# Gated cross attention with a quantised LoRA feed-forward: weights at another byte offset, LoRA products on row tiles, weight steps and end slots in another order

## The chip, the cores and the metric

The kernel runs on one core of a Trainium2 chip. The metric is the device time of one execution in microseconds. The kernel before takes 456.16 us (median of 3 runs, 455.67 to 456.28). The core has a matrix engine (TensorE, PE in the rows), which loads one operand as weights (PEld) and streams the other; VectorE (DVE), ScalarE (ACT) and GpSimd (POOL) for all other arithmetic; SyncE (SP) issues DMAs. Operands lie in SBUF, 128 partitions of which each tile takes a run of bytes; TensorE writes PSUM, eight banks of 2 KB per partition.

## The reference

The inputs are 32 batches of 128 tokens of width 128 (`x`, and `ctx` of the same shape), all in fp32. What is computed:

```python
def layernorm(x): m = mean(x); v = var(x); return (x - m) / sqrt(v + 1e-5)

# cross attention, 16 heads of 64, causal, with a mask over keys
q, k, v = layernorm(x) @ Wq, ctx @ Wk, ctx @ Wv
dots = q_h @ k_h.T / 8, masked where mask or key > query
x = x + tanh(g_xattn) * (concat_h(softmax(dots) @ v_h) @ Wo + bo)

# feed-forward; fake_quant rounds a weight to 8 bits with one scale, max|w| / 127
lin(x, W, b, A, B) = x @ fake_quant(W).T + b + 2 * (x @ A.T) @ B.T     # A, B: LoRA of rank 16
h = gelu(lin(layernorm(x), W_fc, b_fc, A_fc, B_fc))                    # 128 -> 512
x = x + tanh(g_ffn) * lin(h, W_proj, b_proj, A_proj, B_proj)           # 512 -> 128
```

## The kernel before

**Stages.** The batches go through a pipeline of 34 "slots", b = 0 to 33. In slot b TensorE computes the scores of batch b (16 heads), transposes the probabilities of batch b-1 and multiplies them by its values (attend), projects the heads of batch b-2 with Wo, and makes half of the Q, K and V projections of the next pair of batches. Slots 0 and 1 are written out, slots 2 to 13 are three rounds of a hardware loop with four slots in its body, and the slots from 14 on are written out again. Slots 31 to 33 mix into the feed-forward, which then runs over 8 groups of 4 batches: x transposed (turn_x), three products with W1 (ups), gelu, products with W2 (downs).

**Arithmetic.** The Q, K, V and first feed-forward products are made of three single-pass matmuls each (`split3`, L779 to L781): high part by high part, low by high and high by low, where GpSimd, ScalarE and VectorE make the rounded high part and the remainder ("lo"). Scores (L825), transposes (L840), attend (L858), Wo (L870) and downs (L1031) are plain fp32 matmuls. Heads are 64 wide, so a score matmul uses 64 rows, and two heads lie in the two halves of the rows.

**One slot by engine.** VectorE: copies the heads out of PSUM (L539), takes the masked scores with their row minima (mask_max, L518, four groups of four heads), inverts the row sums (L526), copies two of four transposed probabilities (L532) and the values (L491), adds the result to x (L545). ScalarE: exponentials with row sums (L373), the other two copies (L382), copies of Q and K (L367). GpSimd: multiplies the probabilities by the inverse sums (normalise, L249, 128x512 each), splits inputs (L258, L261), and takes reciprocal roots as a power (L238, L316). Each engine runs its own written order of instructions; semaphores stand for the data and the buffers. There is no planner: what runs in which slot is written by hand as tables of slot numbers (`filler`, `fillers`).

**Preparing the feed-forward weights.** In slots 14 to 17 the largest |w| of both matrices is found, in slots 18 to 23 each is quantised in three steps (`quantise`, one a slot). The LoRA product B A is made on TensorE in slots 24 and 25 (`lora_ba`, L978 and L981) into bank O1 and added by VectorE (`add_lora`, L690); attend of the same slot writes O1 too and waits for that addition at its fifth step (`filler_read`). ScalarE rounds W1 in slot 26, GpSimd makes the remainder in slot 27 (L327) and multiplies W2 by the gate in 28 (L332). Statistics of the first three groups (`group_stats`, `group_rstd`, `group_norm`, `group_resid`) are done between slots 27 and 32, and `turned_lo` (L721) makes the remainder of the transposed inputs in 31 and 32.

**SBUF.** Inputs, their split parts (tT_hi, tT_lo), Q, K, V, probabilities and heads begin at multiples of 128 bytes. So do Wq, Wk, Wv and Wo; 640 bytes of small tiles lie ahead of them. The feed-forward weights begin 32 bytes past a multiple of 128. The four LoRA factors are tiles of 16 partitions.

Of the kernel before, what the change touches and what calls it, by code (L numbers as in the profile page):

```python
# [57 lines left out]
def build(nc, x, xc, mask, g_xattn, g_ffn, Wq, Wk, Wv, Wo, bo, W_fc, b_fc, A_fc, B_fc, W_proj,  # L58
          b_proj, A_proj, B_proj, out):
    st = ExitStack()  # L60
    with st:
# [3 lines left out]
        def sem(name):  # L65
# [33 lines left out]
        gates = sb("gates", [P, 2])  # L99
# [5 lines left out]
        W2T = sb("W2T", [P, CHUNKS, P])  # L105
        bfc = sb("bfc", [P, CHUNKS])
        Afc = sb("Afc", [RANK, P])
        Apr = sb("Apr", [RANK, FF])
        BfcT = sb("BfcT", [RANK, FF])
        BprT = sb("BprT", [RANK, P])  # L110
        wabs = sb("wabs", [P, 2])
        wmax = sb("wmax", [2, 1])
        wrow = sb("wrow", [2, P])
        wscale = sb("wscale", [P, 4])

# [9 lines left out]
            for n in ("A0", "A1", "A2", "A3", "T0", "T1", "O0", "O1"))  # L125
# [3 lines left out]
        FIRST_V, CENTRED = (T0, O0), (A0, A1)  # L129
        TURN_X = (O1, O1, O1, O0, O1, O0, O1, O0)  # L130

        (ld_wq0, ld_wq1, ld_wk0, ld_wk1, ld_x0, ld_x1, ld_xc0, ld_xc1, ld_xc2, ld_xc3, ld_mask0, ld_mask, ld_wv0,
         ld_wv1, ld_wo, ld_bias, ld_gate, ld_ffn, ld_lora) = (sem(n) for n in (
             "ld_wq0", "ld_wq1", "ld_wk0", "ld_wk1", "ld_x0", "ld_x1", "ld_xc0", "ld_xc1", "ld_xc2", "ld_xc3",
             "ld_mask0", "ld_mask", "ld_wv0", "ld_wv1", "ld_wo", "ld_bias", "ld_gate", "ld_ffn",
             "ld_lora"))

        (ident_set, consts_set, w_hi, wq_lo, wk_lo0, wk_lo1, wv_hi, wv_lo, gates_ready, wo_ready,
         gbias_ready, lora_ready, wprep, wmax_turned, w1_hi_ready,
         w12_ready) = (sem(n) for n in (  # L140
             "ident_set", "consts_set", "w_hi", "wq_lo", "wk_lo0", "wk_lo1", "wv_hi", "wv_lo",
             "gates_ready", "wo_ready", "gbias_ready", "lora_ready",
# [33 lines left out]
        def _(sp):  # L176
# [24 lines left out]
            sp.dma_start(Afc[:, :], A_fc).then_inc(ld_lora, 16)  # L201
            sp.dma_start(Apr[:, :], A_proj).then_inc(ld_lora, 16)
            sp.dma_start(BfcT[:, :], B_fc).then_inc(ld_lora, 16)
            sp.dma_start(BprT[:, :], B_proj).then_inc(ld_lora, 16)
            sp.dma_start(bfc[:, :], b_fc).then_inc(ld_lora, 16)
# [13 lines left out]
        def _(pool):  # L219
# [44 lines left out]
            def slot(i, c):  # L264
# [3 lines left out]
                if ahead:  # L268
                    pair_rstd(i, c // 2 + 1)
                if isinstance(i, int) and 4 * i + c == 1:  # L270
# [64 lines left out]
            for b in range(LAST + LEAD, BATCHES + 1):  # L335
                slot(LOOPS, b - LAST)
                if b == 27:
                    weight_1_lo()
                if b == 28:
                    weight_2()  # L340
                if b in (27, 29, 31):
                    group_rstd((b - 27) // 2)
                if b in (28, 30, 32):
                    group_resid((b - 28) // 2)
# [5 lines left out]
        def _(act):  # L350
# [34 lines left out]
            def second_copies():  # L385
                for j in range(2):
                    act.wait_ge(qk_done, FEATS + j + 1)
                    act.activation(qk[:, 1, j], A[j][:, :].rearrange("p (a t) -> p a t", a=2),
                                   ACT.Copy).then_inc(qk_out, 2)
# [7 lines left out]
            def slot(i, c, filler=None):  # L397
# [19 lines left out]
                if first:  # L417
                    second_copies()
                elif not second:
                    jobs(i, c, (0, 1))  # L420
# [11 lines left out]
            for j in range(0, FEATS, 2):  # L432
                act.wait_ge(qk_done, j + 1)
                act.activation(qk[:, 0, j], FIRST_BANKS[j][:, :].rearrange("p (a t) -> p a t", a=2),
                               ACT.Copy).then_inc(qk_out, 2)
                if j == 2:
                    weights_hi(Wv_hi, Wv_raw, 0, ld_wv0).then_inc(wv_hi, 1)
                    weights_hi(Wv_hi, Wv_raw, 1, ld_wv1).then_inc(wv_hi, 1)
# [9 lines left out]
            def weight_1_hi():  # L448
                act.wait_ge(wprep, 13)
# [13 lines left out]
            fillers = {26: weight_1_hi, 31: lambda: turned_hi(0), 32: lambda: turned_hi(1)}  # L463
            for b in range(LAST + LEAD, BATCHES + 1):
                slot(LOOPS, b - LAST, fillers.get(b))
            act.wait_ge(ld_lora, 80)
# [7 lines left out]
        def _(dve):  # L474
# [77 lines left out]
            def first_slot():  # L552

                mask_max(0, 0, 1)
# [4 lines left out]
                inverse(0, 0, 1)  # L559
                second_copy(2)  # L560
# [5 lines left out]
            def slot(i, c, filler=None):  # L566
# [26 lines left out]
                soon = not pair_there(i, c, 1)  # L593
                if there(i, c):
# [3 lines left out]
                    inverse(i, c, 1)  # L598
                if filler:
# [5 lines left out]
                if there(i, c) and not soon:  # L605
# [25 lines left out]
            wq_split(1)  # L631
            first_qk_copy(1)
            first_qk_copy(3)
            dve.wait_ge(ld_x0, 16)
            pair_stats(0, 0)
# [4 lines left out]
            first_qk_copy(5)  # L640
# [26 lines left out]
            def quantise(n, step):  # L667

                w, k = Wt[:, n, :], 6 + 3 * n + step
# [17 lines left out]
            def add_lora(n):  # L687
                dve.wait_ge(wprep, 12)
                dve.wait_ge(lora_ready, n + 1)
# [406 lines left out]
```

## Time and profile before

| | |
|---|---|
| median of 3 runs | 456.16 us (455.67 to 456.28) |
| profiled execution | 455.38 us, span 453.4 us |
| TensorE busy | 444.5 us, 98% of the span |
| VectorE, ScalarE, GpSimd busy | 349.0, 325.0, 209.2 us |
| a regular slot | 11.82 us |

The profile is one execution. Its page gives busy time per engine, a strip of the span in 40 slices, the chain of waits that ended last, and the costliest groups of instructions. A timeline lists instructions (or runs of equal ones) with start, duration, engine, source line, output and inputs; a bracket at the end of a line is the idle time just before it on its engine and the instruction whose end it waited for. A matmul in fp32 shows as two records, and its duration holds the latency of the pipeline: the distance between starts is what counts in a row of matmuls. A table of windows gives the busy time of each engine in stretches of the span. A slot is read here from the start of its score matmuls to that of the next ones.

### The profile page before, as it was taken

What the parts mean: (1) busy time and instruction counts of PE and PEld (TensorE: products, weight loads), DVE (VectorE), ACT (ScalarE), POOL (GpSimd) and SP (SyncE); (2) the same over time, 40 slices, a digit from 0 to 9 for tenths busy, and PEclk for the clock granted to TensorE, in tenths of its full rate; (3) what the DMA queues carried; (4) which work ended last, traced back from release to release, by engine and by line L of the source; (5) the groups of instructions that cost most, each with busy time, mean ns of one, the idle gap of its engine ahead of it and who ended that gap; (6) DMA issues with size and microseconds to landing.
All of it is one profiled execution on the core that took longest, in us unless ns stands there. A gap on an engine that the chain in (4) does not pass through costs nothing.

```text
span 453.4 us, 13327 instructions
## 1 busy us (share of the span) xinstructions
PE 444.5 (98%) x4448; PEld 407.1 (90%) x4448; DVE 349.0 (77%) x1635; ACT 325.0 (72%) x1260; POOL 209.2 (46%) x223
## 2 busy tenths in 40 slices
PE   8989999999999999999999999999999999999997
PEld 7869999999999999999999999989998888899897
DVE  4888787878878787888788888887888889745541
ACT  5788777777777777777777888876787777645531
POOL 2665453535453545453536363543547554413420
PEclk9999999999999999999999999999999999999999
DMA  7950000000000000000000000000000000001102
GB/s 228 406 222 2 2 3 1 0 0 0 0 0 0 0 0 1 1 1 2 2 2 1 2 2 1 2 2 2 1 3 2 1 3 1 2 0 48 38 32 72
DMA packets 4643, 12.40 MB, mean 27 GB/s; under 512 B 944, under 2 KB 1616, under 8 KB 4336
## 3 DMA queue, kind: packets, MB, share of 16 engines
q1 hardware_dynamic: 4016, 10.57, 6.1%
q10 hardware_dynamic: 576, 1.18, 0.7%
q8 instruction: 28, 0.46, 0.4%
q14 instruction: 23, 0.19, 0.1%
HBM read 9.65 MB, written 2.10 MB: 26 GB/s over the span
## 4 chain that ended last, share of the span: by engine, by line
PE 89%; DVE 6%; POOL 2%; DMA 1%; issue 1%; ACT 0%; SPq 0%; DVEq 0%; ACTq 0%; POOLq 0%
PE A L825 13%; PE T L840 12%; PE O L858 12%; PE O L870 12%; PE A L779 11%; PE A L781 11%; PE A L780 10%; PE T L1031 6%; DVE prob L518 2%; DMA prob<-in_L_xattn_Wk 1%; DVE v L491 1%; POOL prob L249 1%; PE O L1000 1%; DVE xn L713 0%; ACT prob L373 0%
## 5 line engine op out<-in xcount | busy, mean ns | idle before, releaser
L249 POOL TENSOR_TENSOR prob<-prob,invsum 128x512 f32<-128x512 f32 x128 | 133.8, 1050 | 184.8 <-DVE invsum L526 184.8
L373 ACT ACTIVATE prob<-prob,rowmin 128x128 f32<-128x128 f32 x512 | 198.0, 393 | 0.2 <-DVE rowmin L518 0.2
L518 DVE CUSTOM_DVE_ANT_0 prob<-A,bias,rstd 128x128 f32<-128x128 f32 x512 | 144.0, 348 | 19.1 <-PE A L825 18.2
L373 ACT ACTIVATION_READ_ACCUMULATOR prob<-prob,rowmin 128x1 f32 x512 | 98.7, 193 | 0.0
L382 ACT ACTIVATE probT<-T 128x512 f32<-128x512 f32 x64 | 37.7, 589 | 83.7 <-PE T L840 83.7
L840 PE MATMUL T<-ident,prob 128*128 128x128 f32 x512 | 69.3, 277 | 2.0 <-POOL prob L249 1.5
L825 PE MATMUL A<-qk 64*128 64x128 f32 x1024 | 66.0, 278 | 1.2 <-DVE v L491 0.7
L858 PEld LDWEIGHTS O<-probT,v 128*64 128x64 f32 x1024 | 55.2, 137 | 12.4 <-issue 11.7
L825 PEld LDWEIGHTS A<-qk 64*128 64x128 f32 x1024 | 59.8, 188 | 7.1 <-issue 5.3
L367 ACT ACTIVATE qk<-A 128x512 f32<-128x512 f32 x116 | 62.7, 585 | 3.3 <-PE A L781 2.6
L858 PE MATMUL O<-probT,v 128*64 128x128 f32 x1024 | 63.2, 276 | 0.4 <-DVE tT_lo L721 0.4
L840 PEld LDWEIGHTS T<-ident,prob 128*128 128x128 f32 x512 | 56.3, 141 | 8.0 <-POOL prob L249 3.2
L870 PE MATMUL O<-Wo_sb,headT 128*128 128x128 f32 x512 | 62.9, 275 | 0.0
L870 PEld LDWEIGHTS O<-Wo_sb,headT 128*128 128x128 f32 x512 | 60.0, 192 | 0.1
L491 DVE COPY v<-A 128x512 f32<-128x512 f32 x62 | 42.5, 687 | 17.9 <-PE A L781 17.2
L539 DVE COPY headT<-O 128x512 f32<-128x512 f32 x64 | 43.7, 689 | 13.8 <-PE O L858 13.8
L532 DVE COPY probT<-T 128x512 f32<-128x512 f32 x64 | 43.1, 673 | 2.0 <-PE T L840 2.0
L518 DVE DVE_READ_ACCUMULATOR2_ANT rowmin<- 128x1 f32 x512 | 43.2, 84 | 0.0
L460 ACT ACTIVATE v<-A,bfc 128x512 f32<-128x512 f32 x32 | 21.7, 688 | 22.3 <-PE A L781 22.1
L779 PE MATMUL A<-tT_hi,Wq_hi 128*128 128x256 f32 x120 | 36.5, 304 | 0.4
L781 PE MATMUL A<-tT_hi,Wk_lo 128*128 128x256 f32 x120 | 34.0, 283 | 0.0
L779 PE MATMUL A<-tT_hi,Wk_hi 128*128 128x256 f32 x120 | 33.9, 282 | 0.0
(155 smaller groups left out, 706.7 us busy)
## 6 DMA issues: line engine op xcount, KB each, us to landing
XC<-in_xc SPq DMA_DIRECT2D x1, 3072.0 KB, 20.0
out<-X SPq DMA_DIRECT2D x7, 256.0 KB, 2.0
X<-in_x SPq DMA_DIRECT2D x1, 1664.0 KB, 13.2
XC<-in_xc SPq DMA_DIRECT2D x2, 256.0 KB, 6.0
XC<-in_xc SPq DMA_DIRECT2D x1, 512.0 KB, 9.0
Wo_sb<-in_L_xattn_Wo SPq DMA_DIRECT2D x1, 512.0 KB, 9.7
maskb<-in_mask_BxS_bf SPq DMA_DIRECT2D x1, 448.0 KB, 20.0
X<-in_x ACTq DMA_DIRECT2D x1, 384.0 KB, 6.5
```

The lines of the kernel that those rows point to most:

```text
L249: pool.tensor_tensor(pr, pr, invsum[:, c % 2, 4 * g:4 * g + 4].unsqueeze(2) .to_broadcast([P, 4, P]), ALU.mult).then_inc(prob_done, 1)
L367: act.activation(qk[:, c % 2, j], bank[:, :].rearrange("p (a t) -> p a t", a=2), ACT.Copy).then_inc(qk_out, 1)
L373: e = act.activation(prob[:, c % 2, h, :], prob[:, c % 2, h, :], ACT.Exp, bias=rowmin[:, c % 2, h:h + 1], scale=-1.0, accum_out=rowsum[:, ...
L491: dve.tensor_copy(v[:, c % 2, w // 2, 512 * (w % 2):512 * (w % 2) + 512], bank[:, :])\
L518: m = dve.tensor_tensor_reduce(prob[:, c % 2, h, :], A[g][:, n * P:n * P + P], bias[:, c % 2, :], rstd[:, k:k + 1], FMAX, ALU.add, ALU.min ...
L779: pe.matmul(dst, w_hi, m_hi, start=True, stop=False)
L780: pe.matmul(dst, w_hi, m_lo, start=False, stop=False)
L781: return pe.matmul(dst, w_lo, m_hi, start=False, stop=True)
L825: m = pe.matmul(A[2 * (j // 4) + e][:, j % 4 * P:j % 4 * P + P], qk[rows, par, j, 0, q], qk[rows, par, j, 1, q], start=True, stop=True)
L840: t = pe.transpose(T[g % 2][:, n * P:n * P + P], prob[:, c % 2, 4 * g + n, :], ident[:, :])
L858: m = pe.matmul(O[j // 4][DH * e:DH * e + DH, j % 4 * P:j % 4 * P + P], v[:, par, r, col:col + DH], probT[:, place(j, e), :], start=True, ...
L870: m = pe.matmul(O0[:, 0:P], headT[:, j * P:j * P + P], Wo_sb[:, j, :], start=(j == 0), stop=(j == FEATS - 1))
```

## The change

**Layout.** Only `meanvar` and `rstd` (64 bytes) stay ahead of the weights, the other small tiles go behind them. All projection and feed-forward weights now begin 64 bytes past a multiple of 128; the inputs stay at 0. The LoRA factors come as one zero-padded array of 128 partitions (rows 0 to 15 and 64 to 79 hold the two halves), laid out ahead of the launch, in one DMA in place of four.

**LoRA products.** They move to slots 21 and 28, right behind the scores, as four matmuls of 64 rows by 128 columns in two row tiles, into 256 columns each of O0 and O1. VectorE adds them with two instructions of 256 columns. Attend of the slot waits for that at its first matmul. What TensorE has in order before, from the scores of slot 24:

```order
L825 MATMUL A<-qk 128x128 x16
L840 MATMUL T<-ident,prob 128x128 x8
L870 MATMUL O<-Wo_sb,headT 128x128 x8
L978 MATMUL O<-BfcT,Afc 128x512
L840 MATMUL T<-ident,prob 128x128 x8
```

and now, from the scores of slot 21:

```order
L839 MATMUL A<-qk 128x128 x16
L903 MATMUL O<-factors 128x128 x4
L854 MATMUL T<-ident,prob 128x128 x8
L886 MATMUL O<-Wo_sb,headT 128x128 x8
L854 MATMUL T<-ident,prob 128x128 x8
```

The product stands ahead of both pairs of transposes, next to matmuls of its own shape.

**Weight steps and statistics.** The tables of slots change: `quantise` of W1 in 18, 19, 20 and of W2 in 22, 24, 26; LoRA in 21 and 28; W1's rounding on ScalarE in 22 (was 26), its remainder on GpSimd in 24 (was 27); W2 by the gate in 29 (was 28); `group_stats` 23, 27, 31 (27, 29, 31), `group_rstd` 24, 28, 31 (27, 29, 31), `group_norm` 25, 29, 32 (28, 30, 32), `group_resid` 26, 30, 32 (28, 30, 32). GpSimd before, at the end of slot 27 and in slot 28:

```order
L261 TENSOR_TENSOR tT_lo<-XC,tT_hi 128x512
L327 TENSOR_TENSOR W_lo<-Wt,W_hi 128x512
L316 TENSOR_TENSOR f_rstds<-f_meanvar,power 128x4
L249 TENSOR_TENSOR prob<-prob,invsum 128x512 x4
L332 TENSOR_TENSOR W2T<-Wt,gates 128x512
```

and now, at the end of slot 24 (the first normalise row holds one of slot 23 and three of slot 24, the second is the last of slot 24, which stands in slot 25):

```order
L249 TENSOR_TENSOR prob<-prob,invsum 128x512 x4
L319 TENSOR_TENSOR f_rstds<-f_meanvar,power 128x4
L330 TENSOR_TENSOR W_lo<-Wt,W_hi 128x512
L249 TENSOR_TENSOR prob<-prob,invsum 128x512
L238 TENSOR_TENSOR rstd<-meanvar,power 128x2
```

Root and remainder stand ahead of one normalise only, behind an even slot.

**First and last slots.** On TensorE half of the first scores goes ahead of two K projections. On VectorE the statistics of pair 0 go ahead of two copies, the copy of feature 5 goes to ScalarE, one copy of pair 1 comes from there; in slot 1 the inverse of batch 0's last group goes ahead of the second group of masks, the statistics of pair 1 behind the second inverse, and the second copy of values ahead of the gating of Wo. On GpSimd the root of pair 1 goes behind two normalisations. From slot 30 on the inverse goes ahead of the second masks and `turned_lo` ahead of the copies of values. VectorE before, from the last masks of slot 31 (b = 31) to the copies of heads of slot 32:

```order
L526 RECIPROCAL invsum<-rowsum 128x4
L532 COPY probT<-T 128x512
L545 TENSOR_TENSOR X<-O,X 128x128
L491 COPY v<-A 128x512 x2
L526 RECIPROCAL invsum<-rowsum 128x4
L721 TENSOR_TENSOR tT_lo<-O,tT_hi 128x512
L697 BN_STATS stats<-X 128x6 x4
L702 BN_AGGR f_meanvar<-stats 128x2 x4
L705 TENSOR_SCALAR f_meanvar<-f_meanvar 128x4
L526 RECIPROCAL invsum<-rowsum 128x4
L539 COPY headT<-O 128x512 x2
```

and now:

```order
L533 RECIPROCAL invsum<-rowsum 128x4
L539 COPY probT<-T 128x512
L552 TENSOR_TENSOR X<-O,X 128x128
L737 TENSOR_TENSOR tT_lo<-O,tT_hi 128x512
L498 COPY v<-A 128x512 x2
L533 RECIPROCAL invsum<-rowsum 128x4
L713 BN_STATS stats<-X 128x6 x4
L718 BN_AGGR f_meanvar<-stats 128x2 x4
L721 TENSOR_SCALAR f_meanvar<-f_meanvar 128x4
L533 RECIPROCAL invsum<-rowsum 128x4
L546 COPY headT<-O 128x512 x2
```

The remainder goes ahead of the two copies; the statistics stay where they are.

```diff
...
-        rowmin = sb("rowmin", [P, 2, HEADS])
-        rowsum = sb("rowsum", [P, 2, HEADS])
-        invsum = sb("invsum", [P, 2, HEADS])
-        stats = sb("stats", [P, 4, 6])
         meanvar = sb("meanvar", [P, 4, 2])
         rstd = sb("rstd", [P, 4])
-        power = sb("power", [P, 4])
-        f_meanvar = sb("f_meanvar", [P, 4, 2])
-        f_rstds = sb("f_rstds", [P, 4])
         Wq_hi = sb("Wq_hi", [P, INNER], F32R)
...
+        factors = sb("factors", [P, 2 * P + FF])
+        wrow = sb("wrow", [2, P])
+        rowmin = sb("rowmin", [P, 2, HEADS])
...
+        LORA, LORA_SLOTS = (O0[:, P:P + FF // 2], O1[:, 0:FF // 2]), (21, 28)
...
                 if there(i, c):
                     for g in range(3):
+                        if g == 2 and second:
+                            pair_rstd(0, 1)
                         normalise(i, c, g)
...
+                if b in (24, 28, 31):
+                    group_rstd((24, 28, 31).index(b))
+                if b in (26, 30, 32):
+                    group_resid((26, 30, 32).index(b))
+                if b == 24:
                     weight_1_lo()
-                if b == 28:
+                if b == 29:
                     weight_2()
...
-            def slot(i, c, filler=None):
+            def slot(i, c, filler=None, early=None):
...
                 if there(i, c):
                     mask_max(i, c, 0)
+
+                soon = not pair_there(i, c, 1)
+                if (second or soon) and there(i, c - 1):
+                    inverse(i, c - 1, 3)
+                if there(i, c):
                     mask_max(i, c, 1)
                 if there(i, c - 1):
-                    inverse(i, c - 1, 3)
-                if second:
-                    pair_stats(0, 1)
-                if there(i, c - 1):
+                    if not (second or soon):
+                        inverse(i, c - 1, 3)
                     probT_copy(i, c - 1, 1)
...
+                if second:
+                    pair_stats(0, 1)
+                    values_copy(0, 1, 1)
                 if filler:
                     filler()
...
+                for r in range(2):
+                    half = Wt[:, n, FF // 2 * r:FF // 2 * (r + 1)]
+                    d = dve.scalar_tensor_tensor(out=half, in0=LORA[r], scalar=LORA_SCALE, in1=half,
+                                                 op0=ALU.mult, op1=ALU.add)
+                d.then_inc(wprep, 1)
...
+                if lora_read:
+                    pe.wait_ge(*lora_read)
                 for j in range(FEATS):
...
+            def lora_ba(n):
+
+                pe.wait_ge(ld_lora, 16)
+                for k in range(2):
+                    cut = slice(k * P, k * P + P)
+                    for r in range(2):
+                        a, b = ((Afc[r], BfcT[r][:, cut]), (Apr[r][:, cut], BprT[r]))[n]
+                        m = pe.matmul(LORA[r][:, cut], a, b, start=True, stop=True)
+                m.then_inc(lora_done, 1)
...
+                if lora:
+                    pe.wait_ge(headT_done, 2 * (4 * i + c - 2) + 2)
+                    lora()
                 if there(i, c - 1):
                     turn_probs(i, c - 1, 0)
...
```

## Rows read from the trace of the kernel before

**Rows 1.** The page: span, and the busy time of each engine

```profile
span 453.4 us, 13327 instructions
PE 444.5 (98%) x4448; PEld 407.1 (90%) x4448; DVE 349.0 (77%) x1635; ACT 325.0 (72%) x1260; POOL 209.2 (46%) x223
```

**Rows 2.** Table of windows: slots 1, 2, 24, 28, 30, 31, 32; columns above

```profile
core 0: us, PE busy (x) PEld busy (x) DVE busy (x) ACT busy (x) POOL busy (x), PEclk, DMA share, GB/s
20.41:33.45 13.04, 11.34 (x111) 9.20 (x110) 11.08 (x53) 11.19 (x48) 8.26 (x10) 1.00 0.64 253
33.45:45.27 11.82, 11.82 (x127) 10.99 (x127) 10.50 (x50) 9.75 (x42) 7.17 (x8) 1.00 0.01 2
294.11:307.13 13.02, 13.02 (x131) 11.31 (x129) 10.44 (x50) 9.50 (x39) 5.79 (x6) 1.00 0.01 2
343.82:356.43 12.61, 12.11 (x129) 11.00 (x127) 10.97 (x53) 9.40 (x39) 8.02 (x9) 1.00 0.01 2
368.24:377.97 9.73, 9.18 (x104) 8.11 (x102) 8.99 (x44) 7.08 (x35) 4.06 (x5) 1.00 0.01 3
377.97:388.96 10.99, 9.85 (x109) 8.53 (x107) 10.69 (x51) 8.08 (x37) 5.67 (x6) 1.00 0.01 1
388.96:397.82 8.86, 8.86 (x82) 7.82 (x80) 5.88 (x18) 5.08 (x8) 4.22 (x4) 1.00 0.01 3
```

**Rows 3.** Timeline of TensorE, slot 24: start us, us, engine, line, operation

```profile
294.11 2.06 PE L825 MATMUL A<-qk 64*128 64x128 f32 x32
...
298.90 1.12 PE L978 MATMUL O<-BfcT,Afc 16*128 16x512 f32 x2
...
305.23 1.97 PE L858 MATMUL O<-probT,v 128*64 128x128 f32 x32
```

**Rows 4.** Timeline of VectorE, slot 24

```profile
303.90 0.66 DVE L690 SCALAR_TENSOR_TENSOR Wt<-O,Wt 128x512 f32<-128x512 f32 x1
```

**Rows 5.** Timeline of GpSimd, slot 25 (first row) and the border of slots 27 and 28

```profile
310.99 1.04 POOL L249 TENSOR_TENSOR prob<-prob,invsum 128x512 f32<-128x512 f32 x1 [4.24 <-DVE invsum L526]
...
346.01 1.28 POOL L327 TENSOR_TENSOR W_lo<-Wt,W_hi 128x512 fp32r<-128x512 f32 x1
347.24 1.02 POOL L316 TENSOR_TENSOR f_rstds<-f_meanvar,power 128x4 f32<-128x4 f32 x1
```

**Rows 6.** Timeline of VectorE and TensorE, slots 30 and 31

```profile
377.03 1.81 DVE L713 TENSOR_SCALAR XC<-X,f_meanvar,f_rstds 128x128 f32<-128x128 f32 x4
...
387.93 1.09 PE L858 MATMUL O<-probT,v 128*64 128x128 f32 x16 [0.42 <-DVE tT_lo L721]
```

**Rows 7.** Timeline of VectorE in slot 1, and TensorE's first row of slot 2

```profile
24.64 0.45 DVE L478 BATCH_NORM_STATS2 stats<-X 128x6 f32<-128x128 f32 x2
...
25.85 0.68 DVE L532 COPY probT<-T 128x512 f32<-128x512 f32 x1
...
32.64 0.18 DVE L526 RECIPROCAL invsum<-rowsum 128x4 f32<-128x4 f32 x1 [1.75 <-ACT prob L373]
...
33.45 2.06 PE L825 MATMUL A<-qk 64*128 64x128 f32 x32 [0.42 <-DVE v L491]
```

**Rows 8.** Timeline of TensorE: projections of slot 12, feed-forward of a late group

```profile
157.35 0.28 PE L780 MATMUL A<-tT_lo,Wq_hi 128*128 128x256 f32 x1
...
158.65 0.39 PE L779 MATMUL A<-Wv_hi,tT_hi 128*128 128x512 f32 x1
...
159.35 0.28 PE L779 MATMUL A<-tT_hi,Wq_hi 128*128 128x256 f32 x1
...
422.94 0.60 PE L1000 MATMUL O<-ident,XC 128*128 128x128 f32 x4
423.38 3.74 PE L1031 MATMUL T<-W2T,v 128*128 128x128 f32 x32
...
427.18 0.40 PE L780 MATMUL A<-tT_lo,W_hi 128*128 128x512 f32 x1
...
429.52 0.40 PE L781 MATMUL A<-tT_hi,W_lo 128*128 128x512 f32 x1
```

More of the change, by code:

```diff
@@ L267, in slot @@
                 ahead = c % 2 == 1 and pair_there(i, c, 1)
-                if ahead:
+                second = isinstance(i, int) and 4 * i + c == 1
+                if ahead and not second:
                     pair_rstd(i, c // 2 + 1)
-                if isinstance(i, int) and 4 * i + c == 1:
+                if second:
                     gate_biases()
@@ L383, in probT_copy, with first_copy, second_copy @@
                                ACT.Copy).then_inc(probT_act, 1)
[L385 to L389, printed above, removed]
+            def first_copy(j):
+                act.wait_ge(qk_done, j + 1)
+                return act.activation(qk[:, 0, j], FIRST_BANKS[j][:, :].rearrange("p (a t) -> p a t", a=2),
+                                      ACT.Copy)
+            def second_copy():
+                act.wait_ge(qk_done, FEATS + 1)
+                act.activation(qk[:, 1, 0], A0[:, :].rearrange("p (a t) -> p a t", a=2), ACT.Copy)\
+                    .then_inc(qk_out, 4)
             def jobs(i, c, some):
@@ L431, in _ @@
             weights_hi(Wk_hi, Wk_raw, 1, ld_wk1).then_inc(w_hi, 1)
[L432 to L438, printed above, removed]
+            first_copy(0).then_inc(qk_out, 2)
+            first_copy(2).then_inc(qk_out, 2)
+            weights_hi(Wv_hi, Wv_raw, 0, ld_wv0).then_inc(wv_hi, 1)
+            weights_hi(Wv_hi, Wv_raw, 1, ld_wv1).then_inc(wv_hi, 1)
+            first_copy(4).then_inc(qk_out, 1)
+            first_copy(5).then_inc(qk_out, 1)
+            first_copy(6).then_inc(qk_out, 2)
             exps(0, 0, 0)
@@ L592, in slot @@
                     add_y(i, c - 2)
-                soon = not pair_there(i, c, 1)
+                if early:
+                    early()
                 if there(i, c):
@@ L598, in slot @@
                     inverse(i, c, 1)
+                if second:
+                    pair_stats(0, 1)
+                    values_copy(0, 1, 1)
                 if filler:
@@ L604, in slot @@
                     inverse(i, c, 2)
-                if there(i, c) and not soon:
+                if there(i, c) and not soon and not second:
                     values_copy(i, c, 1)
@@ L911, in slot @@
                 if there(i, c - 1):
-                    attend(i, c - 1, filler_read.get(4 * i + c) if filler else None)
+                    attend(i, c - 1, filler_read.get(4 * i + c) if filler else None,
+                           lora_read.get(4 * i + c) if lora else None)
             def first_project(W_hi, W_lo, j, at, part=range(3)):
@@ L949, in _ @@
             pe.wait_ge(wk_lo1, 1)
-            for j in range(4, FEATS):
-                if j == 6:
-                    pe.wait_ge(qk_out, 2)
-                if j == 7:
-                    pe.wait_ge(qk0_dve, 1)
+            for j in range(4, 6):
                 first_project(Wk_hi, Wk_lo, j, 2 * P)
@@ L959, in _ @@
             scores(0, 0, range(4))
+            for j in range(6, FEATS):
+                first_project(Wk_hi, Wk_lo, j, 2 * P)
             for j in range(4, FEATS):
@@ L973, in _ @@
                     slot(i, c)
-            def lora_ba(n):
-                pe.wait_ge(ld_lora, 80)
-                if n == 0:
-                    m = pe.matmul(O1[:, :], Afc[:, :], BfcT[:, :], start=True, stop=True)
-                else:
-                    for c in range(CHUNKS):
-                        m = pe.matmul(O1[:, c * P:c * P + P], Apr[:, c * P:c * P + P], BprT[:, :],
-                                      start=True, stop=True)
-                m.then_inc(lora_ready, 1)
             def turn_range():
@@ L1077, in layouts @@
     xc = np.concatenate([x, ctx], axis=1).transpose(2, 0, 1).reshape(P, PAIRS * 4 * P)
-    return {name: np.ascontiguousarray(xc) if name == "xc" else lay(name, np.asarray(inputs[name]))
-            for name in _INS}
+    A_fc, B_fc, A_pr, B_pr = (np.asarray(inputs["L0_ffn_" + n]) for n in ("A_fc", "B_fc", "A_proj", "B_proj"))
+    lora = np.zeros((P, 2 * P + FF), A_fc.dtype)
+    for r in range(2):
+        cut = slice(FF // 2 * r, FF // 2 * (r + 1))
+        lora[DH * r:DH * r + RANK] = np.concatenate([A_fc, B_fc.T[:, cut], A_pr[:, cut], B_pr.T], axis=1)
+    own = {"xc": np.ascontiguousarray(xc), "lora": lora}
+    return {name: own[name] if name in own else lay(name, np.asarray(inputs[name])) for name in _INS}
 def kernel(**inputs):
```

120 lines of the change are left out of this document (55 added, 65 removed).

## The prediction

> **What bounds the kernel now.** I read the page first. TensorE is busy for 444.5 us of a span of 453.4 us, 98% [rows 1], so there are some 9 us in which it waits; everything else that it could give back must come out of work that it does. Next I cut the span at the starts of the score matmuls into slots and read each as a window [rows 2]. A regular slot (the second row) takes 11.82 us with TensorE busy for all of it, while VectorE has 10.50, ScalarE 9.75 and GpSimd 7.17 us: TensorE's own work sets the length, at a granted clock of 1.00 in every row, the 2.4 GHz level. The reader is to see four kinds of slot that differ from it. Slot 1 (20.41 to 33.45) takes 13.04 us with TensorE busy for 11.34. Slot 24 takes 13.02, all of it busy, so 1.20 us are extra work; slot 25 is as long to 0.03 us. Slot 28 (12.61) is 0.79 over the regular one, with half a microsecond of plain waiting in it. Slots 30 and 31 (9.73 and 10.99) have fewer matmuls, and TensorE waits for 0.55 and 1.14 us in them, while slot 32 (8.86) has no wait. Each of the four answers to one part of the change. Last I read the timelines of single engines around these places, for what TensorE waits for, and the starts of projection matmuls in a regular slot, for what the layout might alter.
>
> **LoRA products.** Before, slot 24 has one 16-row product of 512 columns (two passes, 1.12 us) and slot 25 four of 128 columns [rows 3]. They go, so two slots give back 1.20 each: 2.40 us. Added are four matmuls of 64 rows by 128 columns in each of slots 21 and 28. I price them by the scores that stand just ahead of them, which have the same shape and the same two row tiles: 16 in 2.06 us [rows 3], 0.129 each, so 8 x 0.129 = 1.03 us. Net -1.37. Bounds: at the old price per 128 columns (1.12 / 4 = 0.28) the eight cost 2.24 and only 0.16 is won; if they vanish behind other work, 2.40 is won. Two waits come with them. The products wait for the head copies on VectorE, which stand at the start of VectorE's slot, two microseconds of scores ahead. The attend matmuls of the same slot now wait for VectorE's addition at their first matmul and not at their fifth; queued behind that wait is all of TensorE. In slot 24 the addition ends at 304.56 [rows 4] and attend starts at 305.23 [rows 3], 0.67 us later. The new slot is about 0.7 us shorter for TensorE (0.5 in place of 1.2 us of products), but the product also stands some 3 us earlier in it, so the addition comes off VectorE's queue and not off the product. I take this wait as covered; uncovered it costs a few tenths in two slots.
>
> The Trainium skill (TensorEngine Tiling (Array Packing), section Key Properties) says that changing the tiling mode drains TensorE. By it the old 16-row products would each have paid a drain that the new ones, in the mode of the scores ahead of them, don't; the 0.08 us between 1.20 and 1.12 leaves little room for one, so the sum would move by 0.1 to 0.2 us at most.
>
> **Weight steps.** Slot 28's stall comes from GpSimd: the low half of W1 (1.28 us) and the FFN's reciprocal root (1.02) run back to back from 346.01 to 348.26 [rows 5], ahead of the normalisation whose result the next transposes need. The change puts both behind slot 24's third normalisation. The first row of that group shows the room there: in the slots after even ones GpSimd sits idle for 4.24 us before that normalisation, against 1.28 + 1.02 = 2.30. VectorE's FFN statistics and normalisation of groups 0 and 1 go two to four slots earlier, into slots of 10.5 busy of 11.82 us, so 1.81 us more (the size of such a step, [rows 6]) makes VectorE late by half a microsecond in some of them; it has slack of that order, since the copies it is late with are waited for at the next slot's start. I take -0.79, whole; bounds 0 (the wait only moves to slot 23 to 29) and -0.79.
>
> **First slots.** In slot 1 VectorE runs statistics for pair 1 from 24.64 until the copy of transposed probabilities at 25.85 [rows 7], so 1.21 us stand ahead of a copy that TensorE needs. Then a reciprocal waits 1.75 us for ScalarE [rows 7], and the value copy behind it ends just ahead of 33.45, where the scores of slot 2 have waited 0.42 us for it [rows 7]. After the change the statistics stand behind the slot's masks, and the second value copy ahead of that reciprocal. Following the chain with these durations, slot 2 starts at about 32.0 and not 33.45: the 1.21 go, and some 0.2 of the last wait, since the projection ahead of the copy then ends it. So -1.4. Best case -1.7 (slot 1 waits for 13.04 - 11.34 = 1.70 in all). Worst case +0.7: ScalarE has one 128x512 copy more ahead of its first exponentials, worth 0.68 by the copy of [rows 7], and gives nothing back.
>
> **Last slots.** VectorE's normalisation of group 1 (1.81 us, [rows 6]) leaves the end of slot 30, and the reciprocal and the low half of the turned inputs go forward in slot 31, where the attend matmuls wait 0.42 us for the latter [rows 6]. Slot 31 can lose its 1.14 us of waiting and slot 30 about a quarter of a microsecond. But the third group's statistics stay in slot 31 with GpSimd's 1.02 us root behind them, ahead of a normalisation of 1.04 [rows 5]; slot 32 comes that much earlier and now waits for these. I reckon that 0.95 of 1.4 is given back: net -0.45. Bounds: the waits of both slots, -1.69, and +0.3.
>
> **Layout.** All weights go from a byte offset of 0 (or 32, FFN) to 64 past a multiple of 128; activations stay at 0. In the trace a projection matmul of 256 columns follows the last after (158.65 - 157.35) / 11 = 0.118 us, one of 512 columns after (159.35 - 158.65) / 3 = 0.233; the FFN's of 512 columns, with its weights at 32, after (429.52 - 427.18) / 10 = 0.234 [rows 8]. Offsets 0 and 32 read alike, and the pitch goes with the columns that stream, 1.97 times for twice as many, with one weight load each. Were loading in collision with streaming, the 512-column one would have the same surcharge as the 256-column one. So I take 0. But no row shows an offset of 64, and these matmuls are many: 24 of 256 and 6 of 512 columns a slot in 30 slots, 96 of 512 in the FFN. One nanosecond per 256 columns is 36 x 30 + 192 = 1272 ns, 1.27 us. The plain matmuls bound it from below: a record of a plain transpose takes (423.38 - 422.94) / 4 = 0.110 us [rows 8], close to the 0.107 that 256 columns make at one in each cycle of 2.4 GHz. A projection at that pitch would be 8 ns faster: -10.2 us. From above, the scores' 0.129 per matmul is the slowest pitch of this size in the trace, 11 ns over: +14.0 us, which nothing calls for.
>
> On this part the Trainium skill holds two rules against each other. Its page TensorE: Matmul & The Clock Gate, section Step-by-step: what each phase is for, says that weight load and streaming read memory through ports of their own; by that the offset is worth nothing, and the doubled surcharge at 512 columns agrees. The section Back-to-back issue gap gives 216 ns for 512 columns where the rows have 233: by that something takes 17 ns, and an estimate of the page for its removal is about -11 us.
>
> **The sum.** -1.37 - 0.79 - 1.4 - 0.45 + 0 = -4.0 us. The profiled execution took 455.38 us (2 us around the span), 0.8 under the median of 456.16. 455.4 - 4.0 = 451.4; beside the median, 452.1.
>
> **Rivals.**
> A, the offset matters: streamed activations and loaded weights lie at the same remainder before, and this stretches every projection matmul. For it: 0.118 against 0.110, the same share at both sizes, and plain matmuls without it; 32 bytes may be too little to part them. Against it: no dependence on the weight load. It would show as a shorter regular slot: at the full 8 ns 11.82 - 0.29 = 11.53. Time: 452.1 - 10.2 = 442; half of it 447.
> B, the steps are worth half: VectorE is the next to be late in slots 22 to 29, or the start gives nothing. For it: 10.50 of 11.82 us busy; TensorE's wait in slot 1 has several causes in a row. Against it: 4.24 us of room on GpSimd. Time: 453.7 to 455.5.
> C, the offset costs: at 64 each projection matmul takes longer. 4.0 / 1.27 = 3.2 ns per 256 columns eat up all that is won, a regular slot of 11.93; from 3.9 ns the kernel is slower by more than can be told from no change. For it: all rows at 64 are unseen. Against it: 0 and 32 read alike. At 6 ns, half way to the scores' pitch: 452.1 + 7.6 = 459.7.
> D, the LoRA products on row tiles take as long as before, through waits for the addition: 452.1 + 1.4 = 453.5, inside B's reach.
>
> **How the numbers follow.** The forecast has 0.52, with its own range of 450.4 to 453.7; A 0.30 (441 to 450), B with D 0.10, C 0.08. The range for 8 in 10 goes from 441.5 to 455.0: it leaves out C, part of B and the far end of A. A change of 0.2% (0.9 us) is about what can be told from none. Faster than that, under 455.25: the forecast, A and most of B, 0.86. Same: the rest of B and a C that just cancels the gain, 0.07. Slower, over 457.07: C, 0.07.
>
> **What would show it.** Windows of a regular slot: 11.82 means that the layout is nothing, 11.5 is A, over 11.9 is C. Slots 24 and 25 should be at the regular length, 21 and 28 at 0.5 over it with no wait ahead of attend; slot 28 without the wait for GpSimd. Slot 2 should start near 32.0. Slots 30 and 31 should be shorter together by 1.4 and slot 32 longer by 0.95, waiting for a normalisation on GpSimd. Wrong it is if the regular slot moves by more than 0.05, which 20 such slots would make a microsecond of.

## The result and the profile after

The changed kernel takes 447.86 us (median of 4 runs, 447.14 to 448.88) against 455.92 us of the kernel before on the same chip: a ratio of 0.983, 95% interval [0.980, 0.985], 8.1 us less, about twice the 4.0 forecast. The page of its profiled execution, span and busy time of each engine:

```profile
span 445.7 us, 13339 instructions
PE 439.2 (99%) x4454; PEld 404.1 (91%) x4454; DVE 349.4 (78%) x1637; ACT 323.6 (73%) x1260; POOL 209.6 (47%) x223
```

TensorE lost 5.3 us of work against [rows 1], and 2.4 us of waiting; both had to go for a result of this size. Slots 1, 2, 21, 24, 28, 30, 31 and 32 as windows (columns as in [rows 2]):

```profile
20.71:32.17 11.46, 11.02 (x111) 9.25 (x110) 11.18 (x53) 10.14 (x43) 8.00 (x10) 1.00 0.80 323
32.17:43.88 11.71, 11.71 (x128) 10.89 (x126) 10.61 (x50) 10.13 (x44) 7.66 (x8) 1.00 0.01 2
255.24:267.39 12.15, 12.15 (x136) 11.34 (x134) 9.83 (x46) 9.15 (x40) 5.75 (x7) 1.00 0.01 3
290.81:302.51 11.70, 11.70 (x128) 10.89 (x126) 10.13 (x50) 9.15 (x40) 6.94 (x8) 1.00 0.01 2
337.63:349.79 12.16, 12.16 (x137) 11.34 (x135) 10.43 (x51) 9.16 (x40) 6.53 (x8) 1.00 0.01 2
361.49:371.19 9.70, 9.22 (x104) 8.14 (x102) 8.89 (x44) 7.15 (x35) 4.35 (x5) 1.00 0.01 3
371.19:380.75 9.56, 9.52 (x108) 8.62 (x107) 8.68 (x43) 7.02 (x32) 4.60 (x5) 1.00 0.01 3
380.75:390.20 9.45, 9.22 (x82) 7.77 (x81) 6.46 (x22) 6.27 (x14) 5.27 (x5) 1.00 0.01 2
```

Against [rows 2]: slot 1 is 1.58 us shorter; the regular slot 0.11, with TensorE still busy for all of it; slot 24 and 25 are regular; 21 and 28 have 0.44 more than a regular one and no wait; slot 31 is 1.43 shorter and slot 32 0.59 longer. The granted clock is 1.00 throughout. The sum by place: slots 2 to 29 take 329.32 us in place of 334.79, -5.47, of which -1.55 are LoRA (-1.20 - 1.23 + 2 x 0.44), -0.79 the wait of slot 28, and the rest, -3.1, is 28 times 0.11. From the first projection (6.71 us before, 6.90 after) to slot 2 it is -1.47 in these two traces; the last slots are -0.87 (-0.03, -1.43, +0.59); the feed-forward behind them takes 55.54 us in both.

The regular slot's 0.11 us is in the starts of the projections, which answer to [rows 8]:

```profile
154.94 0.28 PE L793 MATMUL A<-tT_lo,Wq_hi 128*128 128x256 f32 x1
...
156.19 0.39 PE L792 MATMUL A<-Wv_hi,tT_hi 128*128 128x512 f32 x1
...
156.88 0.28 PE L792 MATMUL A<-tT_hi,Wq_hi 128*128 128x256 f32 x1
...
426.37 0.39 PE L793 MATMUL A<-tT_lo,W_hi 128*128 128x512 f32 x1
...
428.47 0.39 PE L793 MATMUL A<-tT_lo,W_hi 128*128 128x512 f32 x1
```

256 columns: 1.25 / 11 = 0.114 us, was 0.118; 512 columns of Wv: 0.69 / 3 = 0.230, was 0.233; in the feed-forward 2.10 / 9 = 0.233, was 0.234. In the regular slots TensorE waits for no other engine: it is its own pace that changed.

### The profile page after: what moved, and what is told of

Same layout as the page of the kernel before. It is cut to its first block, busy times and chain, and to the rows that moved or that the text cites. A ratio compares the mean times of both kernels' runs of the same rounds, so it can differ in the third digit from the quotient of the medians.

```text
span 445.7 us, 13339 instructions
## 1 busy us (share of the span) xinstructions
PE 439.2 (99%) x4454; PEld 404.1 (91%) x4454; DVE 349.4 (78%) x1637; ACT 323.6 (73%) x1260; POOL 209.6 (47%) x223
## 4 chain that ended last, share of the span: by engine, by line
PE 92%; DVE 4%; DMA 1%; ACT 1%; issue 1%; POOL 0%; SPq 0%; DVEq 0%; POOLq 0%
PE A L839 14%; PE O L874 13%; PE T L854 13%; PE O L886 13%; PE A L792 11%; PE A L794 10%; PE A L793 10%; PE T L1050 6%; DVE prob L525 2%; DMA prob<-in_L_xattn_Wk 1%; PE O L1019 1%; DVE v L498 0%; DVE qk L556 0%; ACT prob L376 0%; POOL Wk_lo L286 0%
## 5 line engine op out<-in xcount | busy, mean ns | idle before, releaser
L376 ACT ACTIVATION_READ_ACCUMULATOR prob<-prob,rowmin 128x1 f32 x512 | 100.3, 196 | 0.0
L793 PE MATMUL A<-tT_lo,Wq_hi 128*128 128x256 f32 x120 | 33.3, 278 | 0.0
## 6 DMA issues: line engine op xcount, KB each, us to landing
Wo_sb<-in_L_xattn_Wo SPq DMA_DIRECT2D x1, 512.0 KB, 10.2
```

The lines of the kernel that those rows point to most:

```text
L376: e = act.activation(prob[:, c % 2, h, :], prob[:, c % 2, h, :], ACT.Exp, bias=rowmin[:, c % 2, h:h + 1], scale=-1.0, accum_out=rowsum[:, ...
L793: pe.matmul(dst, w_hi, m_lo, start=False, stop=False)
```

## The experiments

**Is it the distance between weights and inputs?** Four layouts, the other three parts left alone. (Distance here is the address of Wq less that of tT_hi, in bytes of a partition. All tiles between the two have sizes that are multiples of 256, other than the small tiles, 640 bytes before and 64 now; so in remainders of 256 the kernel before has 128 and the changed kernel 64.)

```diff
+        sb("pad", [P, 16])             # e1: 64 bytes; e2: [P, 24], 96 bytes; e4: 64 bytes, kernel before
         Wq_hi = sb("Wq_hi", [P, INNER], F32R)
```
```diff
+        sb("pad0", [P, 16])            # e3
         tT_hi = sb("tT_hi", [P, 2, 4 * P], F32R)
         tT_lo = sb("tT_lo", [P, 2, 4 * P], F32R)
+        sb("pad1", [P, 16])
```

> The changed kernel with 64 unused bytes ahead of Wq, so that all weights lie at a multiple of 128 again, like the inputs; the small tiles stay behind the weights, everything else as changed. Theory 1 (streamed operand and loaded weights collide when they lie at the same remainder of 128): the regular slot goes back from 11.71 to 11.82 us, the pitch of the 256-column projections from 114 to 119 ns and of the 512-column ones from 229 to 233, and the time to about 451.1 (0.11 x 28 = 3.1 us more). Theory 2 (it was the place of the small tiles that VectorE and ScalarE write, or something else in the layout): slot stays at 11.71, time at 448.

> The changed kernel with 96 unused bytes ahead of Wq: weights at 32 past a multiple of 128. Theory 1 with a unit of 64 bytes: 32 lies in the same unit as 0, slot 11.82, time 451.1. Theory 1 with a unit of 32 bytes or less: 32 is as good as 64, slot 11.71, time 448. Theory 2: 448.

> The changed kernel with 64 unused bytes ahead of the split inputs tT_hi and tT_lo and 64 behind them: weights stay at 64, and the inputs now lie at 64 too. Theory 1 (the relative remainder counts): as in the run with both at 0, slot 11.82, time 451.1. Theory 2 or an absolute alignment of the weights: slot 11.71, time 448.

> The kernel before with nothing but 64 unused bytes ahead of Wq: weights at 64 (FFN weights at 96), small tiles ahead of them as before, all orders as before. Theory 1: regular slot 11.71, slots 24 and 25 at 12.91 and 12.94, slot 28 at about 12.5, and the time 3.1 to 3.4 us less than before, about 452.6. Theory 2: slot 11.82, time as before, 456.

Measured: 450.82 us (ratio 0.989 [0.987, 0.990]), 451.45, 450.65, and 455.41 (0.999 [0.998, 1.000]). The windows of e1 (slots 2, 21, 24, 28), and of e4 (slot 2):

```profile
32.64:44.45 11.81, 11.81 (x128) 10.98 (x126) 10.59 (x50) 10.22 (x45) 7.64 (x8) 1.00 0.01 2
257.81:270.08 12.27, 12.27 (x136) 11.43 (x135) 9.83 (x46) 9.16 (x39) 5.81 (x7) 1.00 0.01 3
293.72:305.54 11.82, 11.82 (x128) 10.99 (x127) 10.18 (x50) 9.16 (x39) 6.95 (x8) 1.00 0.01 2
341.00:353.27 12.27, 12.27 (x137) 11.44 (x135) 10.42 (x51) 9.16 (x39) 6.53 (x8) 1.00 0.01 2
```
```profile
33.40:45.20 11.80, 11.80 (x127) 10.96 (x127) 10.49 (x50) 9.73 (x42) 7.17 (x8) 1.00 0.01 2
```

e1 and e3 bear theory 1 out: with the old distance the slot is 11.82 again, wherever the small tiles are, and moving the inputs by 64 like the weights (e3) undoes the gain as well. So it is the distance that counts and not the place of the weights alone. e2, at 11.83 us, fits theory 1 only with a unit of 64 bytes. e4 contradicts theory 1 as it was put: 64 bytes more on the kernel before give 0.02 us a slot. Either the distance has a longer period than 128, or e4 lacked something else.

**The period, and the layout alone.** e4 has distance 192 in remainders of 256, not 64. On the kernel before 448 bytes make it 64; on the changed kernel 256, 448 and 32 bytes make it 320, 512 and 96.

```diff
+        sb("pad", [P, 112])            # e5, kernel before; e6: [P, 64]; e7: [P, 112]; e8: [P, 8]; e11: [P, 56]
         Wq_hi = sb("Wq_hi", [P, INNER], F32R)
```

> The kernel before with 448 unused bytes ahead of Wq and nothing else: Wq to Wo then start as far past the split inputs as in the changed kernel, counted in remainders of 512 (64), where 64 bytes alone had made it 192. Theory 3 (the distance of weights and inputs counts over more than 128 bytes, 256 or 512): regular slot 11.71 us, pitch 114.6 ns for 256 columns, time 3.1 to 3.3 us under before, about 452.7. Theory 4 (the distance alone does nothing; the gain in the changed kernel needs the small tiles behind the weights): slot 11.80 to 11.82, time 455.4 to 456.

> The changed kernel with 256 unused bytes ahead of Wq: distance 320 in remainders of 512, 64 in remainders of 256. Theory 3 with a period of 256: slot 11.71, pitch 114.6 ns, as changed. With a period of 512: another pitch, between 114 and 120 ns, slot 11.7 to 11.85. Theory 4: 11.71.

> The changed kernel with 448 unused bytes ahead of Wq: distance 0 in remainders of 512 (and of 256). Theory 3: the pitch at the full remainder 0, unseen so far; if nearness is what collides, the worst, 120 ns or more and a slot of 11.85 or more; if it is the lag between the two reads, anything from 114 on. Theory 4: 11.71.

> The changed kernel with 32 unused bytes ahead of Wq: distance 96, between 64 (slot 11.71) and 128 (11.82). Theory 3: a pitch between 114.6 and 119.1 ns, slot 11.71 to 11.82. Theory 4: 11.71.

> The changed kernel with 224 unused bytes ahead of Wq: distance of weights and inputs 32 in remainders of 256. Theory 3 (the distance in remainders of 256 counts): 0 gives 119.2 ns and 64 gives 114.6 to 115.6 for 256 columns, so 32 should lie between or beside them, 114 to 119, slot 11.70 to 11.82. Were 64 the edge of a good stretch below it, 32 would be as good or better, 11.71 or less.

e5, slots 2, 24 and 28:

```profile
34.12:45.85 11.73, 11.73 (x126) 10.90 (x126) 10.49 (x50) 9.66 (x42) 7.16 (x8) 1.00 0.01 2
292.82:305.76 12.94, 12.94 (x130) 11.23 (x129) 10.45 (x50) 9.54 (x40) 5.85 (x6) 1.00 0.01 2
342.21:354.83 12.62, 12.00 (x128) 10.90 (x127) 10.96 (x53) 9.48 (x40) 8.07 (x9) 1.00 0.01 2
```

The layout alone gives 453.42 us, ratio 0.994 [0.993, 0.996]: 2.6 us; LoRA's extra in slot 24 and the wait in 28 are all there. Theory 3 holds with a period of 256 (e6, 448.38, has e5's pitches to 0.1 ns), theory 4 falls. e6 to e11 and e13 to e16 were timed once each (448.4 to 451.1 us), so what is read from them rests on the starts in their traces. All distances seen, means over the distances from one start to the next in slots 4 to 14 (512 columns: the matmuls with Wv), without the steps at the border to plain fp32 matmuls:

```
distance mod 256    256 columns   512 columns   slot     run
  0                   119.2 ns      233.3 ns    11.82    e7
 32                   118.7         228.9       11.79    e11
 64                   114.6         228.8       11.71    changed
 64                   115.6         231.7       11.74    e5, e6, e12
 96                   118.6         233.2       11.81    e8
128                   119.1         231.5       11.82    before, e1
160                   119.7         231.7       11.83    e2
192                   117.8         233.9       11.80    e4
224                   117.0         232.7       11.77    e16
```

64 is the best of eight. The others follow no order of nearness: 0 is no worse than 128, where e7's expectation had 120 ns or more if nearness counted, and 224 has 117.0 where 118 to 119 were expected. What in the chip the distance acts on, no run shows.

The mean at 64 is made of two paces. Slot 20 of the changed kernel, the matmuls of Wq and Wk behind the slot's first ones of Wv:

```profile
251.17 0.28 PE L792 MATMUL A<-tT_hi,Wq_hi 128*128 128x256 f32 x1
...
251.77 0.28 PE L794 MATMUL A<-tT_hi,Wk_lo 128*128 128x256 f32 x1
...
252.45 0.28 PE L794 MATMUL A<-tT_hi,Wk_lo 128*128 128x256 f32 x1
```

The first five steps take 0.60 / 5 = 0.120 us, the next six 0.68 / 6 = 0.113, and nearly all others of the slot 0.113 too. In e12 the twelve ahead of Wv go at 118 ns and the twelve behind it at 113 to 114; that is most of the difference between 11.74 us a slot and the changed kernel's 11.71. e5 and e6 have e12's pattern in slots 4 to 14, and both run at 11.71 in later slots (18 to 23 of e5, from 20 on in e6). e12 has the changed kernel's layout, and its code in all slots to 16, so neither selects between the two; what does stays open.

**Which matmuls?** Wv, Wo and the feed-forward alone at the old distance (e13), Wq and Wk alone (e14), the low parts alone (e15).

```diff
+        sb("pad0", [P, 16])            # e13; e14: [P, 16] ahead of Wq_hi and [P, 48] here
         Wv_hi = sb("Wv_hi", [P, INNER], F32R)
```
```diff
+        sb("pad0", [P, 16])            # e15, so for Wk_lo and Wv_lo; [P, 48] ahead of Wk_hi, Wv_hi, Wo_sb
         Wq_lo = sb("Wq_lo", [P, INNER], F32R)
```

> The changed kernel with 64 unused bytes ahead of Wv: Wq and Wk stay at distance 64 from the inputs, Wv, Wo and the FFN weights go to 128, where before had them. By the pitches of the runs so far (256 columns 119.1 at 128 and 114.6 at 64, 24 a slot; 512 columns 231.5 and 228.8, 6 a slot): 0.108 of the 0.113 us belong to Wq and Wk, slot 11.71 to 11.74. Rival (the saving hangs on the whole sequence, so that Wv at 128 throws the projections behind it off as well): slot about 11.77.

> The reverse: Wq and Wk at distance 128, Wv, Wo and the FFN weights at 64. By the pitches: only 6 x 2.8 = 17 ns saved, slot 11.80. Rival (the state behind Wv's matmuls sets that of the next projections): half of the saving, about 11.77.

> The changed kernel with the low parts Wq_lo, Wk_lo and Wv_lo 64 bytes further, at distance 128, the high parts at 64. In each feature the matmuls are high x high (L79x first), high weights x low inputs, low weights x high inputs. Theory 5a (the surcharge falls on the matmul that streams while weights at the bad distance are loaded for the next one): the second of three goes from 114 to 118 ns, the other two stay at 113 to 115. Theory 5b (it falls on the matmul that uses them): the third goes up. Slot 11.74 to 11.76 by either. Were all three to go up, the surcharge is not that of single loads.

Slots of 11.72, 11.82 and 11.80 us. Wq and Wk carry all but 0.01 us; Wv alone gains nothing that a slot shows. In e15 the first and the second matmul of each three take 119 ns to the next start and the third 115 to 116: neither 5a nor 5b, which each wanted one. The low weights' distance costs three quarters of what both parts' costs (118.0 ns on average, 119.1 for both, 114.6 for none), but on which load stays open.

**The start.** The statistics of pair 1 back ahead of the copy:

```diff
+                    if second:
+                        pair_stats(0, 1)
                     probT_copy(i, c - 1, 1)
...
-                    pair_stats(0, 1)
                     values_copy(0, 1, 1)
```

> The changed kernel with one edit of the start undone: in slot 1 the statistics of pair 1 stand again ahead of the first copy of transposed probabilities. Theory (they cost the start their 1.21 us): from the first projection to slot 2's scores 1.0 to 1.2 us more than the 25.2 of the changed kernel, the copy late by as much and TensorE waiting for it or for the masks behind it. Rival (the gain of the start is that of the value copy ahead of the inverse and of the scores ahead of two projections): 0 to 0.3 us more. The rest of the trace as changed.

Slot 1 of e9 and then of the changed kernel, VectorE and TensorE:

```profile
25.88 0.47 DVE L485 BATCH_NORM_STATS2 stats<-X 128x6 f32<-128x128 f32 x2
...
27.40 0.68 DVE L539 COPY probT<-T 128x512 f32<-128x512 f32 x1
...
28.23 0.63 PE L855 MATMUL T<-ident,prob 128*128 128x128 f32 x4 [0.81 <-DVE probT L539]
```
```profile
25.10 0.69 DVE L539 COPY probT<-T 128x512 f32<-128x512 f32 x1
...
26.05 1.04 PE L854 MATMUL T<-ident,prob 128*128 128x128 f32 x8
```

Slot 1 takes 12.99 us in place of 11.46: the statistics cost 1.52 us there (27.40 - 25.88) and all of it is in the slot, more than the 1.21 of before, since their last step took 0.71 us in place of 0.41. The other runs with the changed start have 11.38 to 11.52 us in slot 1, and e4 and e5, with the old one, 13.03 and 13.04. The stretch from the first projection to slot 2 is a weaker measure: 26.55 us in e9 and 26.74 before, against 25.27 in the changed kernel, but 24.8 to 25.7 in the other runs with the same start, which differ ahead of slot 1. The rival falls: in slot 1 the rest of the start's edits are worth 0.05 us without this one (12.99 against 13.04).

**LoRA on one row tile.**

```diff
-        halves = [factors[DH * r:DH * r + DH] for r in range(2)]
+        halves = [factors[0:DH] for r in range(2)]
```

> The changed kernel with both halves of each LoRA product in rows 0 to 63, so that all four matmuls lie in one row tile; the second half is made of the first half's factors. Theory (two row tiles run side by side, and that makes 0.44 us of 1.2): slots 21 and 28 go from 12.15 to about 12.6, 0.88 over the regular slot. Rival (the place behind the scores, in their mode, makes it cheap): they stay at 12.15.

The four matmuls of slot 21, changed kernel, then e10:

```profile
257.13 0.61 PE L903 MATMUL O<-factors 64*128 64x128 f32 x8
```
```profile
257.71 1.05 PE L903 MATMUL O<-factors 64*128 64x128 f32 x8
```

12.59 us in slots 21 and 28, 0.88 over the regular slot: twice 0.44. (This kernel leaves the second half's factors out, so only its timing says anything.) The two row tiles run side by side, and that is what the price rests on; the 0.3 us that are left between 0.88 and the 1.20 of before were not taken apart.

**Slot 32.** What slot 31 won came back in part. VectorE and TensorE in the changed kernel:

```profile
380.61 0.84 DVE L713 BATCH_NORM_STATS2 stats<-X 128x6 f32<-128x128 f32 x4
...
382.17 1.26 DVE L546 COPY headT<-O 128x512 f32<-128x512 f32 x2
...
383.49 0.66 PE L1019 MATMUL O<-ident,XC 128*128 128x128 f32 x4 [0.23 <-DVE headT L546]
```

The statistics (380.61 to 382.17) stand ahead of the copies of heads. A second, smaller wait is inside the next transposes, on GpSimd's normalisation behind the root:

```profile
383.33 1.02 POOL L319 TENSOR_TENSOR f_rstds<-f_meanvar,power 128x4 f32<-128x4 f32 x1
384.32 1.04 POOL L249 TENSOR_TENSOR prob<-prob,invsum 128x512 f32<-128x512 f32 x1
...
384.87 1.20 PE L854 MATMUL T<-ident,prob 128*128 128x128 f32 x8
```

The normalisation ends at 385.36, and the fifth transpose starts behind it, so that the eight take 1.20 us and not 1.04. A version with all of the statistics and roots earlier (e16 is the same with 160 unused bytes ahead of Wq):

```diff
-                if b in (24, 28, 31):
+                if b in (18, 26, 30):       # group_rstd; group_resid (24, 28, 32)
...
-                if b in (23, 27):           # and group_stats(2) in 31, group_norm in 25, 29
+                if b in (17, 25, 29):       # group_stats; group_norm in 23, 27
```

> The changed kernel with the statistics and roots of the three early FFN groups in slots 17, 25, 29 and 18, 26, 30, and the normalisations of the first two in 23 and 27. Theory (slot 32 waits for the third group's statistics on VectorE and its root on GpSimd): slot 32 goes from 9.45 us to its length without a wait, 8.9, slot 31 stays at 9.56 or falls a little, time 0.5 to 0.6 us under the changed kernel, about 447.4. Rival (VectorE's copies of heads and its other work in slot 32 hold TensorE up): 9.4 and 447.9, and a wait may show in slot 18 or 24.

> The kernel with the FFN statistics ahead (slots 17, 25, 29), and 160 unused bytes ahead of Wq: distance 224 in remainders of 256, the last multiple of 32 not yet seen. By its neighbours (192: 117.8 ns, 0: 119.2) 118 to 119 ns, slot 11.80 to 11.82, time about 450. A distance better than 64 would show as a slot under 11.71 and under 447. Slot 32 at 8.85, as in the run with the statistics ahead, whatever the layout.

Slots 31 and 32 of e12:

```profile
371.97:381.53 9.56, 9.52 (x109) 8.63 (x107) 8.68 (x44) 7.03 (x32) 4.34 (x5) 1.00 0.01 3
381.53:390.36 8.83, 8.83 (x81) 7.80 (x81) 5.25 (x12) 6.10 (x14) 4.23 (x4) 1.00 0.01 2
```

The 0.62 us are back in the trace: 0.45 from the start of the first transposes to that of the first Wo matmuls, between which the copies of heads had been waited for, and 0.17 in the second transposes. e12 moves statistics and root together, so this share is read from the starts and not from a run of each. Slot 19 lost 0.2 us of its own. The time is 447.18 us, ratio 0.981 [0.979, 0.982]: the lowest median, but not to be told from the changed kernel's by its interval. e16 has the same short slot 32 and a time of 448.35 at distance 224, under the 450 expected.

## Why the prediction was right or wrong

- **The step that failed** is the layout's: "So I take 0". It measured -3.1 us by slots, 2.6 alone on the kernel before, 3.0 alone on the changed one, and so makes up most of the 4.1 us by which the forecast missed. The regular slot moved by 0.11 us, over the 0.05 that the prediction had set as its own sign of being wrong. Two of its arguments were bad. "Offsets 0 and 32 read alike" compared Wv with the feed-forward's W1. In remainders of 256 these lie at 128 and 160, both among the slow distances; and W1's pitch, 233.5 ns at 160 and 233.2 at 64, doesn't show what Wq and Wk show. "Were loading in collision with streaming, the 512-column one would have the same surcharge" took the whole surcharge as one thing. What the distance removes is 4.5 ns at 256 columns and 2.8 at 512 (where the input is loaded and Wv streams): it does not grow with the columns, as a collision would have it by the prediction's own test. The rest of the surcharge stays. That it is a collision is argued, not shown. I also counted in remainders of 128, where 256 decides.
- Rival A was right that the place of weights and inputs relative to each other counts, and wrong on which places are good: by it distance 192 would do as well as 64, and it gains 0.02 us a slot. It gave 10.2 us in full and 5.1 by half, against 3.1. That the time came within 1 us of its 447 is in part luck, since the other parts gave more than forecast.
- **LoRA**, -1.37 forecast: -1.55, the products 0.44 us a slot and not 0.52. No wait ahead of attend: the addition ends at 264.94, attend starts at 265.50.

```profile
264.22 0.72 DVE L706 SCALAR_TENSOR_TENSOR Wt<-O,Wt 128x256 f32<-128x256 f32 x2
...
265.50 1.97 PE L874 MATMUL O<-probT,v 128*64 128x128 f32 x32
```

- **Weight steps**, -0.79 forecast and measured, but for a reason that the prediction had half. It put slot 28's stall to GpSimd alone. The trace of before has two waits there, the longer one for VectorE's copy of values, which stands behind the normalisation of group 0:

```profile
349.33 0.65 PE L840 MATMUL T<-ident,prob 128*128 128x128 f32 x4 [0.21 <-POOL prob L249]
...
352.83 1.81 DVE L713 TENSOR_SCALAR xn<-X,f_meanvar,f_rstds 128x128 f32<-128x128 f32 x4
...
356.43 2.06 PE L825 MATMUL A<-qk 64*128 64x128 f32 x32 [0.30 <-DVE v L491]
```

The change took that normalisation to slot 25, which has its regular length with it, so both waits went. No run parts the two. GpSimd in slot 24, against [rows 5]: root and remainder fill the room, and 2.22 us of it are left.

```profile
300.89 1.04 POOL L249 TENSOR_TENSOR prob<-prob,invsum 128x512 f32<-128x512 f32 x1 [0.25 <-DVE invsum L533]
301.88 1.02 POOL L319 TENSOR_TENSOR f_rstds<-f_meanvar,power 128x4 f32<-128x4 f32 x1
302.87 1.27 POOL L330 TENSOR_TENSOR W_lo<-Wt,W_hi 128x512 fp32r<-128x512 f32 x1
306.37 1.04 POOL L249 TENSOR_TENSOR prob<-prob,invsum 128x512 f32<-128x512 f32 x1 [2.22 <-DVE invsum L533]
```

- **First slots**, -1.4 forecast: -1.47, and -1.58 in slot 1 alone, by the edit that the prediction named. The executions differ by up to 1 us ahead of slot 1, so an agreement to 0.1 us is luck.
- **Last slots**, -0.45 forecast: -0.87. Slots 30 and 31 gave the 1.4 together, but all of it in slot 31; slot 30 kept its wait. Given back were 0.59, not 0.95, and only 0.17 of it by GpSimd's root ahead of a normalisation: the larger part by VectorE's statistics ahead of the copies of heads.
- B, C and D fell: slots 22 to 29 have no wait, the worst distance costs 0.6 ns over the old one, and no attend waits for the addition.
- The other parts together: e1, which has them without the layout, is 5.1 us under before, and the places in the changed kernel's trace add up to 4.7, against the 4.0 forecast.
- The Trainium skill's page TensorE: Matmul & The Clock Gate, section Step-by-step: what each phase is for, has weights and streamed data on ports that don't take from each other; here their distance in memory moves the pitch from 119.1 to 114.6 ns, and the measurement decides. The Trainium skill's section Back-to-back issue gap, on the same page, gives about 216 ns for 512 columns as the gap of an isolated matmul. The best mean here is 228.8, and the -11 us estimated from it was farther from the measured -3.1 than 0 was.

## What to carry to other kernels

A term that no row shows and that is multiplied by a thousand matmuls should enter the sum weighted by its chance, and not as 0 from rows of other matmuls. Place the weights of long runs of single-pass matmuls at several distances from what they stream against and read the pitch from one trace each: it costs a few hundred unused bytes and is settled to about a nanosecond. Before an extra step is put into a slot, look for the engine's idle time just ahead of the next thing waited for; where there is enough of it, as on GpSimd here, the step is free, and where it stands ahead of a copy that TensorE needs, it is paid in part (slot 32, 0.45 of 1.56 us) or in full (slot 1 of e9, 1.52).

## What the runs showed of the hardware

- Single-pass matmuls that load new weights each time run at 114.6 to 119.7 ns for 256 columns, by the distance of weights and streamed operand in remainders of 256 bytes. Plain fp32 matmuls (Wo: 111.7 ns at every distance) don't answer to it. The feed-forward's 512 columns do by 3 ns at most, and not at 64: 230.4 ns where W1 lies at distance 0 (e7), 232.5 to 233.6 elsewhere.
- The same code and layout ran at 11.71 or 11.74 us a slot in different executions, 0.03 x 28 = 0.8 us, about half the spread of the changed kernel's times.
- The start differs by up to 1.2 us between executions: the first projection began at 6.71, 6.90, 7.70 and 7.91 us (before, changed, e1, e9). The cause was not tested; the arrival of the first weights is a guess.
